# A layer norm's last product over the nodes: one VectorE product of two inputs, or eight ScalarE copies with a scale column

## What was changed

The product of the node rows with the reciprocal deviation leaves VectorE's `normalise_nodes`, where only the reciprocal stays. ScalarE gets a new step `scale_nodes`, the last in its order, for the same group: eight copies of 64 columns, one for each node of a partition, each with one column of the reciprocals as its scale. The waits for the reciprocal and, in l0, for the store of the group two before go with it. VectorE's reciprocal now also waits for the copies of the group before, which read the one buffer of reciprocals.

```diff
+                def scale_nodes(gr, p=p, ph=ph):
+                    g, b, q = gr.n, gr.q % 2, gr.q
+                    if ph in s["nstd_ready"].at:
+                        act.wait_ge(*s["nrstd_ready"].after(ph, g))
+                        a = nres[b][:, :, :]
+                        if not p.node_bias and not p.node_resid:
+                            act.wait_ge(*nstored.after(ph, gr.back(2)))
+                            a = nbank(p, b)[:, :].rearrange("p (j d) -> p j d", d=D)
+                        for j in range(NT):
+                            last = A.activation(nres[b][:, j, :], a[:, j, :], ACT.Copy, scale=nstat["rstd"][:, j:j + 1])
+                        last.then_inc(s["nres_ready"].sem, 1)
...
+                        order.append((0, scale_nodes))
                         run_skewed(act, order)
...
                     if ph in s["nstd_ready"].at:
                         dve.wait_ge(*s["nstd_ready"].after(ph, g))
+                        dve.wait_ge(*s["nres_ready"].after(ph, g - 1))
                         V.reciprocal(nstat["rstd"][:, :], nstat["std"][:, :]).then_inc(s["nrstd_ready"].sem, 1)
-                        dve.wait_ge(*s["nrstd_ready"].after(ph, g))
-                        a = nres[b][:, :, :]
-                        if not p.node_bias and not p.node_resid:
-                            dve.wait_ge(*nstored.after(ph, gr.back(2)))
-                            a = nbank(p, b)[:, :].rearrange("p (j d) -> p j d", d=D)
-                        V.tensor_tensor(nres[b][:, :, :], a, bc(nstat["rstd"][:, :], NT), ALU.mult).then_inc(
-                            s["nres_ready"].sem, 1)
```

## The computation

```python
def _layernorm(x, axis=-1, eps=1e-05):
    m = jnp.mean(x, axis=axis, keepdims=True)
    v = jnp.var(x, axis=axis, keepdims=True)
    return (x - m) / jnp.sqrt(v + eps)
...
x = _layernorm(x + _L0_gnn_ref(x, deg_isqrt[:, None], src, dst, 100000), axis=-1)
x = _layernorm(x + _L1_gnn_ref(x, ..., src, dst), axis=-1)
x = _layernorm(x + _L2_gnn_ref(x, src, dst, ...), axis=-1)
x = _layernorm(x + _L3_gnn_ref(x, src, dst, ...), axis=-1)
```

## Where the time went without the edit

| what | us |
|---|---|
| median of 3 runs | 6643.03 (6638.59 to 6651.21) |
| the profiled execution, its own time | 6632.26 |
| its span | 6630.2 |
| PE, DVE, ACT, POOL busy in the span | 4526.7, 4225.0, 2498.9, 4670.5 |
| l0: node products start at 710.2 to 1191.3, a group | 4.96 |
| l1: node adds start at 1211.1 to 1706.6, a group | 5.11 |
| l2c: node adds start at 3977.3 to 4502.2, a group | 5.41 |
| l3c: node adds start at 5540.3 to 6107.9, a group | 5.85 |

### One profiled run, no edit

The page is one execution under the profiler, slowest core; times in us unless marked ns, Lnnn a source line. Parts: engine busy times, 40 slices in busy tenths (PEclk is TensorE's granted clock), DMA queues, the critical chain, the costliest instruction groups (busy, mean ns, idle before and its releaser), DMA issues.

```text
span 6630.2 us, 125772 instructions
## 1 busy us (share of the span) xinstructions
PE 4526.7 (68%) x24961; PEld 3149.3 (47%) x24961; DVE 4225.0 (64%) x11602; ACT 2498.9 (38%) x5012; POOL 4670.5 (70%) x4343
## 2 busy tenths in 40 slices
PE   5660677677788887776998865557888887887000
PEld 4440566667555544443665544444554555665000
DVE  6662799888544597875776649995444446998000
ACT  6660355455444311111221114445555554554000
POOL 7770677677666487776887777776776776665777
PEclk9995788787899988887999985558999998787555
DMA  5549877677677655555787658997776777887111
GB/s 106 104 102 24 171 212 213 183 208 205 191 217 216 173 90 80 82 79 83 155 155 134 131 105 259 268 267 200 210 210 191 210 211 207 244 247 210 46 46 41
DMA packets 1434335, 1075.03 MB, mean 162 GB/s; under 512 B 906210, under 2 KB 1087778, under 8 KB 1434236
## 3 DMA queue, kind: packets, MB, share of 16 engines
q1 hardware_dynamic: 1107820, 931.20, 47.4%
q0 software_dynamic: 225952, 141.24, 17.0%
q10 hardware_dynamic: 100464, 1.61, 4.2%
HBM read 710.83 MB, written 391.04 MB: 166 GB/s over the span
## 4 chain that ended last, share of the span: by engine, by line
POOL 21%; issue 12%; DMA 8%; DVE 8%; PE 1%; SPq 1%; DVEq 1%; POOLq 0%; ACT 0%; ACTq 0%
POOL stack L710 11%; DMA T<-summed,idx_sum 5%; POOL T L696 5%; POOL out_rows L677 4%; DVE nres L1501 2%; DVE key L1564 1%; DMA T<-nres 1%; DMA T<-res 1%; DVE res L1479 1%; DVE nres L1487 1%; DVE res L1473 1%; DVE nstat_var L1522 1%; POOL T L690 1%; DVE nres L1551 1%; DMA FA<-res 1%
## 5 line engine op out<-in xcount | busy, mean ns | idle before, releaser
L813 PE MATMUL bank<-eye,stack 128*128 128x128 f32 x2744 | 519.2, 321 | 852.9 <-DVE stack L1354 243.9
L1564 DVE TENSOR_TENSOR_SCAN key<-side,key,bank 64x512 f32<-64x512 f32 x686 | 869.9, 1268 | 274.3 <-PE bank L911 253.0
L710 POOL DMA_INDIRECT stack<-G,idx_src_own x784 | 761.9, 972 | 317.2 <-issue 259.7
L710 POOL DMA_INDIRECT stack<-T,idx_src_own x784 | 750.2, 957 | 296.2 <-issue 295.9
L813 PEld LDWEIGHTS bank<-eye,stack 128*128 128x128 f32 x2744 | 359.2, 164 | 953.3 <-issue 951.7
L939 PE MATMUL bank<-wide,brows 128*68 128x512 f32 (+5 forms) x1568 | 693.4, 592 | 0.0
L1051 ACT ACTIVATE wide_n<-bank 128x512 f32<-128x512 f32 x686 | 412.0, 601 | 571.7 <-PE bank L823 551.5
L696 POOL DMA_INDIRECT V<-summed,idx_sum x294 | 473.4, 1610 | 196.8 <-issue 131.2
L696 POOL DMA_INDIRECT T<-summed,idx_sum x294 | 467.9, 1591 | 198.7 <-DMA T<-summed,idx_sum 106.2
L710 POOL DMA_INDIRECT got<-XH,idx_src x392 | 370.5, 945 | 287.4 <-DMA XH<-wide_n 168.3
L677 POOL DMA_INDIRECT out_rows<-wide_rows,idx_out x392 | 385.4, 983 | 160.4 <-issue 120.9
(11 more groups left out here) (279 smaller groups left out, 10620.4 us busy)
## 6 DMA issues: line engine op xcount, KB each, us to landing
side<-same_d SPq DMA_DIRECT2D x784, 128.0 KB
T<-nres SPq DMA_DIRECT2D x294, 256.0 KB
nrows<-T SPq DMA_DIRECT2D x294, 256.0 KB
src_rows<-src_d SPq DMA_DIRECT2D x196, 256.0 KB
shared<-T SPq DMA_DIRECT2D x196, 256.0 KB
G<-nres SPq DMA_DIRECT2D x196, 256.0 KB
nrows<-G SPq DMA_DIRECT2D x196, 256.0 KB
T<-res SPq DMA_DIRECT2D x294, 128.0 KB
```

The lines of the kernel that those rows point to most:

```text
L710: pool.indirect_dma_start(into[q][:, j, 0:w], None, table[p.fwd], bass.IndirectOffsetOnAxis(idx_all[p.fwd_idx][:, cols[j]], 0)).then_inc(g ...
L813: last = T.transpose(tile_of(bank[b][0:width, :], j), stack[q][:, j, 0:width], eye[:, :])
L1564: V.tensor_tensor_scan(key[b][0:D, :], side[q][:, :], a, key[1 - b][0:D, EG - 1:EG], p.agg[0], p.agg[1]).then_inc(s["agg_ready"].sem, 1)
```

## Measured

Run time went up by 5.5%.

The changed kernel took 7004.7 us (median of 4 runs, 6980.63 to 7035.86) against 6642.62 us before: 362 us more, a ratio of 1.0546 with a 95% interval of 1.0494 to 1.0598. The profiled execution took 6980.63 us, its span is 6978.7 us.

What follows compares the result with a forecast made beforehand. The prediction took a loop from ScalarE's late copies over the node rows' store to bound l1, l2c and l3c. (1.9 + 1.1 + 1.8 + 0.1) x 98 = 480 us more gave 7120 us, range 6900 to 7330.

Steps and rivals of the forecast that it cites:

- Little can be won, since the gathers pace l1: GpSimd's gathers need 5.1 us a group in l1; gains nothing in l0 and l1, at most 0.3 in l2c, 0.7 in l3c.
- A loop closes over the node rows' store in l1: In l1, copies 2.3, issue 0.24, landing 2.4, add 0.68, square 0.62, evacuation 0.60, handovers 0.2: 7.0 us against 5.11.
- l2c goes by the same loop, without the evacuation, at 6.5: In l2c the loop over the node rows' store has no evacuation: 6.5 us a group against 5.41, 1.1 more.
- l3c goes by the loop of l1 with a second add, at 7.7: In l3c the loop over the node rows' store has a second add: 7.7 us a group against 5.85, 1.8 more.
- l0 gains nothing and loses 0.1 us, as its ScalarE merely fills up: In l0 no add waits for the node store; ScalarE merely fills up, 0.1 us a group more.
- ScalarE merely too full: Rival from the experiments, without a stated chance: ScalarE simply has too much work with the eight copies; about 7000 us.

## Afterwards

### Why the prediction was right on the slowdown and too high on its size

The change sent the product of the node rows with the reciprocal deviation from one VectorE instruction to eight ScalarE copies, in the four stages that end in a layer norm. The main cause of the 362 us: the product moved to the end of ScalarE's turn, behind the squares and the evacuation of later groups, and takes 2.00 us there instead of 0.69, so the stores behind it start late and hold their two buffers until after the next add wants them. This was shown by opening that alone: with four buffers of node rows and four of edge rows, and the same work on every engine, the kernel fell from 1.0546 to 1.0153 of the time before, and the three stages with the new wait fall by 1.26 (l1), 0.95 (l2c) and 0.76 (l3c) us a group, 288 us over 97 intervals, while the same buffers give the kernel with the product on VectorE 28. What is left, 1.12 us a group in l3c or 109 us, goes with ScalarE's fuller turn, for which TensorE and VectorE wait there: the eight copies as mere load beside the product on VectorE, with no store behind them, took l3c from 5.85 to 6.83. l2c is 0.10 us a group faster with the copies than without, once both have the buffers. The forecast was 480 us: l1 was put about 67 us too high, l2c 39, l0 7.

- *Little can be won, since the gathers pace l1.* Right. With four buffers of node rows and of edge rows l1 runs at 5.06 us a group with either form of the product, and the gathers' own time and issue are 5.1. VectorE's 0.69 us were not on the path.
- *A loop closes over the node rows' store in l1: copies, store, landing, next add into the same buffer, square, evacuation, copies, 7.0 us.* The mechanism is right and was seen piece by piece; its terms were too large. It measured 6.23 us in one group and 6.32 in the mean. The copies were put at 2.3 us and took 2.00, the landing at 2.4 us and took 2.11, and the step from evacuation to copies was put at a full 0.60 and took 0.50 (the copies start 0.10 us before the evacuation ends), and the add, the square and the handovers were put at 1.50 and took 1.38. Terms of the sum that were mis-sized, 0.7 us a group or 67 us.
- *l2c goes by the same loop, without the evacuation, at 6.5 (7.0 less 0.60 is 6.4).* This step failed. It measured 6.11, and the wait that ended last was for the store of the edge rows (117.0 us in 83 groups, against 1.7 for the node rows). The prediction followed the buffers of VectorE and left out SyncE's order: the node store that waits for the copies holds up the loads and the next edge store behind it, 4.46 us in one group. With four node buffers alone l2c stayed at 6.08, with four edge buffers alone it only fell to 5.96, with both to 5.16: the loop that was forecast is there, at 5.96, but a second one of nearly the same length stands ahead of it.
- *l3c goes by the loop of l1 with a second add, at 7.7.* The number came out (7.64), but by luck, and the step is wrong in part. With its terms as measured the loop takes 7.04 us in a turn in which TensorE is on time; the rest is a wait that was put at nothing: 0.61 us a group in which the evacuation ahead of the copies waits for TensorE. The terms that were too large made up for it. TensorE itself now waits for the gathered rows (`got_t`), which ScalarE evacuates for it only after the copies (113.6 us in 79 groups, where it stood still for 1.5 us before), and its granted clock over the stage is 0.72, where it was 0.80; the shares of the two were not told apart. With four buffers of node and edge rows l3c is still at 6.88; with got_t evacuated ahead of the copies as well it is at 6.47. The rest is open between VectorE's wait for the late root, the waits for TensorE and the clock.
- *l0 gains nothing and loses 0.1 us, as its ScalarE merely fills up.* Right: 5.00 to 5.03 us a group. Its node rows come straight from PSUM, no add writes into the buffers, and the copies wait for the store themselves.
- *ScalarE merely too full*, a rival that the prediction did not name, was not the cause in l1 and l2c: the same eight copies beside the product on VectorE, with nothing waiting for them, cost 1.2% of the whole instead of 5.5%, and left l1 and l2c at 5.16 and 5.39. In l3c they make 0.98 of the 1.79 us a group by which it grew.

The price of a copy could be had closer. The Trainium skill, "ScalarE: Activation LUTs", section "What ACT_TABLE_LOAD costs", gives an activation with immediates 186 ns and 0.833 ns an element, 93 ns for each operand column, and an overlap of about 93 ns back to back. By that page an estimate for eight copies of 64 columns is 8 x 332 - 7 x 93 = 2005 ns; the trace agrees, with 336 ns for one and 2.00 us for eight.

### What to carry to other kernels

When an operation changes engines, first ask where in the new engine's turn it stands and what starts only after it: here a store, its buffer, and everything behind that store in an in-order queue. Go round each such loop (operation, store, landing, next use of the buffer, back to the operation) and hold its sum against the stage's pace, once for each buffer pair; two loops of nearly one length hide each other, so opening one shows little. Check by experiment with deeper buffers in both kernels and with the load alone, since those two tell a wait for a buffer from work. Where the load alone costs as much as what is left, as in l3c, look for who waits for the busier engine.

### What the runs showed of the hardware beyond that

A store of 256 KB freed its buffer 2.11 us after its issue in l1 (2.31 in the next group), while one of 128 KB took 3.34 us in l2c (3.49 in the group before); the smaller one was issued 0.77 us after another transfer on SyncE's queue, the larger one had waited for its data. Whether that order makes the difference was not tried. And the phase r2, whose operations are the same in all kernels, runs at 8.6 to 8.7 us a group in the five kernels with four buffers of node rows, of edge rows or of both, and at 8.2 to 8.3 in the others; between 3260 and 3900 us its granted clock is 0.94 in those five, and 0.96 to 0.97 in the others. Memory taken up alone does not do it: the kernel with the copies as load has a tile of 2 KB a partition more, as much as four edge buffers add, and r2 ran at 8.30 there. Why was not tried.
